# The down stage's row normalisation, moved from VectorE to GpSimd

### What does this kernel compute?

```python
def _layernorm(x, axis=-1, eps=1e-05):
    m = jnp.mean(x, axis=axis, keepdims=True)
    v = jnp.var(x, axis=axis, keepdims=True)
    return (x - m) / jnp.sqrt(v + eps)

# x: 8 batches of 512 rows of 256
x = x + cross_attention_0(_layernorm(x), ctx, ctx, mask, ...)
x = x + quantised_ffn(_layernorm(x), ...)            # up, silu * gate, down: the down stage ends here
x = x + cross_attention_1(_layernorm(x), ctx, ctx, ...)  # 16 heads; Q = _layernorm(x) @ W_q.T + b_q
x = x + recurrent_ffn(_layernorm(x), ...)
return x
```

### Which lines change?

GpSimd, which computes the reciprocal root `rs`, goes on to normalise the four tiles of the batch by it, with the operation that VectorE used; VectorE's function `normalise` and its call are gone. VectorE's `bn_aggr` overwrites `mv`, which GpSimd now reads for longer, so it waits for the normalisation of the batch before.

```diff
                 chain.link(last)
+                wait(dve, s["xn_done"], b)
                 for i in range(ST):
                     last = nc.vector.bn_aggr(mv[:, i, :], stats[:, i, :])
                 last.then_inc(s["ln_done"], 1)
-
-            def normalise(b):
-                dve.wait_ge(s["rs_done"], b + 1)
-                wait(dve, s["xt_full"], KC * b)
-                for i in range(ST):
-                    last = nc.vector.tensor_scalar(xn[:, i, :], x[:, b * ST + i, :], mv[:, i, 0:1], rs[:, i:i + 1],
-                                                   ALU.subtract, ALU.mult)
-                last.then_inc(s["xn_done"], 1)
...
                 if i + 2 < B:
                     clip(i + 2)
-                if i < B:
-                    normalise(i)
...
                 nc.gpsimd.tensor_tensor(rs[:, :], var_eps[:, :], m["minus_half"][:, :], ALU.pow)\
                     .then_inc(s["rs_done"], 1)
+                pool.wait_ge(s["rs_done"], i + 1)
+                wait(pool, s["xt_full"], KC * i)
+                for t in range(ST):
+                    last = nc.gpsimd.tensor_scalar(xn[:, t, :], x[:, i * ST + t, :], mv[:, t, 0:1], rs[:, t:t + 1],
+                                                   ALU.subtract, ALU.mult)
+                last.then_inc(s["xn_done"], 1)
```

### What did one profiled run look like?

One profiled execution on the slowest core, in us unless ns is written; L12 is line 12 of the kernel. 1 busy time (PEld: TensorE's weight loads), 2 busy tenths in 40 slices (PEclk: granted clock), 3 DMA queues, 4 the chain that ended last, 5 costly groups with the idle time before them and its releaser, 6 DMA issues. The chain is left out here.

```text
span 1164.1 us, 19913 instructions
## 1 busy us (share of the span) xinstructions
PE 969.4 (83%) x6610; PEld 609.8 (52%) x6610; DVE 845.5 (73%) x1712; ACT 674.1 (58%) x1161; POOL 294.4 (25%) x304
## 2 busy tenths in 40 slices
PE   1799999997377488579899999999999999999770
PEld 0688787776122255344444555545555455555550
DVE  5478888888599688587787686876868678680317
ACT  4355556564488686216666666666667566675222
POOL 3114445454323254260000111201111011110324
PEclk9999999999599689769999999999999999998995
DMA  7633333321010024421222112122121221200004
GB/s 219 204 114 105 104 103 103 106 92 56 18 36 27 28 62 133 137 69 48 56 68 68 49 54 62 41 68 53 50 68 51 53 61 49 61 3 1 1 1 148
DMA packets 76428, 82.35 MB, mean 71 GB/s; under 512 B 41152, under 2 KB 55360, under 8 KB 76352
## 3 DMA queue, kind: packets, MB, share of 16 engines
q1 hardware_dynamic: 74608, 79.20, 23.4%
q10 hardware_dynamic: 1744, 2.16, 0.6%
HBM read 54.34 MB, written 26.48 MB: 69 GB/s over the span
## 5 line engine op out<-in xcount | busy, mean ns | idle before, releaser
L1568 DVE TENSOR_REDUCE heads_minus_max<-banks 128x1 f32<-128x512 f32 x512 | 340.9, 687 | 131.4 <-PE banks L1728 128.7
L1480 ACT ACTIVATE heads_prob<-banks 128x512 f32<-128x512 f32 x512 | 293.9, 598 | 202.6 <-PE banks L1719 198.1
L1740 PE MATMUL banks<-heads_prob,heads_values 128*32 128x512 f32 x1024 | 139.7, 618 | 0.0
L1728 PE MATMUL banks<-k_stack,q_stack 48*128 48x512 f32 x256 | 113.7, 469 | 13.7 <-DMA heads_values<-v_scratch 9.4
L1728 PE MATMUL banks<-heads_k_stack,heads_q_stack 48*128 48x512 f32 x256 | 103.7, 440 | 7.0 <-DVE heads_minus_max L1568 6.8
L1719 PE MATMUL banks<-heads_q_stack,heads_k_stack 50*128 50x512 f32 x256 | 103.0, 436 | 6.0 <-ACT heads_prob L1480 5.9
L1719 PE MATMUL banks<-q_stack,k_stack 50*128 50x512 f32 x256 | 100.8, 430 | 4.6 <-ACT heads_prob L1480 4.5
L1697 PE MATMUL banks<-heads_x_parts,weights 64*128 64x512 f32 x576 | 91.4, 422 | 5.0 <-ACT heads_gate_g L1511 1.7
L1648 POOL TENSOR_TENSOR heads_gate_i<-heads_gate_i,heads_gate_g 128x1024 f32<-128x1024 f32 x8 | 19.1, 2387 | 299.6 <-ACT heads_gate_g L1511 299.6
L1697 PE MATMUL banks<-c_parts,weights 64*128 64x512 f32 x576 | 86.3, 403 | 0.0
L1719 PEld LDWEIGHTS banks<-q_stack,k_stack 50*128 50x128 f32 x256 | 45.5, 187 | 64.5 <-ACT heads_prob L1480 49.9
(11 more groups left out here) (250 smaller groups left out, 1937.9 us busy)
## 6 DMA issues: line engine op xcount, KB each, us to landing
mask_in<-in_mask SPq DMA_DIRECT2D x8, 1024.0 KB, 5.4
k_scratch<-attend_k SPq DMA_DIRECT2D x64, 128.0 KB
q_scratch<-h SPq DMA_DIRECT2D x32, 256.0 KB
v_scratch<-attend_v SPq DMA_DIRECT2D x32, 168.0 KB, 6.2
heads_values<-v_scratch SPq DMA_DIRECT2D x32, 168.0 KB
ctx_in<-in_ctxT SPq DMA_DIRECT2D x8, 512.0 KB, 6.2
x<-in_x SPq DMA_DIRECT2D x8, 512.0 KB, 5.9
k_stack<-k_scratch SPq DMA_DIRECT2D x32, 128.0 KB
```

The lines of the kernel that those rows point to most:

```text
L1480: nc.scalar.activation(prob[:, kc % 2, head, :], s2[st % 2], ACT.Exp, scale=0.25).then_inc(s["exp_done"], 1)
L1568: nc.vector.tensor_reduce(minus_max[:, tile, head:head + 1], s1[st % 2], AX_X, ALU.max, negate=True).then_inc(s["max_done"], 1)
L1728: nc.tensor.matmul(s1[st % 2], q_st[g][at, slot, tile * P:(tile + 1) * P], k_st[g][at, slot, :], start=True, stop=True).then_inc(s["s1_ful ...
L1740: last = nc.tensor.matmul(out_bank[32 * j:32 * j + 32, :], values[:, g, kc, VW * j:VW * j + 32], prob[:, kc % 2, j, :], start=(kc == 0), s ...
```

### What were the times without the change?

| | |
|---|---|
| median of 3 runs | 1170.8 us (1169.84 to 1175.01) |
| the profiled execution, its span | 1165.89 us, 1164.1 us |
| busy over the span: TensorE, VectorE, ScalarE, GpSimd | 83%, 73%, 58%, 25% |
| normalisation (line 1206), first and last start | 408.1 and 474.2 us |
| one batch of the down stage, 440.40 to 450.10 us: busy TensorE, VectorE, ScalarE, GpSimd | 7.45, 8.47, 8.77, 5.00 us |
| transposes of one batch on TensorE (line 1281, 8 of them) | start at 448.37, 1.09 us |
| high parts of x on ScalarE (line 1128, 2 of them) | start at 449.68, 1.08 us |

### What was predicted before the run?

The down stage was taken as bound by integers, queries' high and low parts, statistics and clip; about 1 us won over batches with a clip and about 1 us at the stage's end gave 1169 us, between 1165 and 1175.

### Did it help?

Change in run time: +1.7%.

The change makes the kernel slower: 1187.54 us (median of 6 runs, 1183.76 to 1198.48) against 1170.32 us of the kernel before, measured beside it, a ratio of 1.0168, 95% interval [1.0107, 1.023]. The forecast of 1169 us, with a range from 1165 to 1175 us, missed on the slow side.

A forecast was written before the change was run, and what follows sets the result against it.

The forecast's parts named there:

- the price of the pieces on GpSimd: Down stage, normalisation on GpSimd: four pieces of 128x256 should cost 1.3 to 1.8 us, near VectorE's 1.38 us.
- The rival: Down stage: scalars read per partition slow GpSimd's four pieces to 3.2 us, 9 us in eight batches, 1179 us; chance 0.10.
- what limits the stage when the pieces are short: Down stage: integers, queries' high and low parts, statistics and clip set the 9.70 us batch; 0.15 to 0.2 us winnable.
- the slack: Down stage, turned rows behind queries' high parts on ScalarE: normalisation has about 0.6 us spare, about 2 us in all.

### Why was the prediction wrong?

**The main cause.** GpSimd takes 4.85 us a batch for the normalisation that VectorE did in 1.38 us, and the ring of root, normalisation, turn, parts of `x`, statistics and root again, in which each step waits for the one before it, carries that through all eight batches. The stage grew from 75.05 to 100.31 us, and the kernel from 1170.32 to 1187.54 us, a ratio of 1.0168 [1.0107, 1.023]. Each piece is long because it subtracts and multiplies. With a minimum and a maximum in place of the subtraction and the product, at the same place and with the same waits, the four pieces took 1.50 us, the stage 72.87 us, and the kernel was not to be told from the one before (ratio 1.0023 [0.9987, 1.0059]).

**The step that failed: the price of the pieces on GpSimd.** The prediction put four pieces of 128x256 at 1.3 to 1.8 us. It took the price from a one-input operation on 128x1024 in the feed-forward phase, 1039 ns. Engine, shape class and number of inputs agreed, but that row is a minimum and a maximum, and this one a subtraction and a product. With minimum and maximum the estimate holds (403 ns a piece, 1.50 us together). With subtraction and product by constants a piece takes 1071 ns, and the two scalars read per partition bring it to 1224 ns, 4.85 us for the four. The prediction let the normalisation grow to about 2 us before it would hold the ring; the true price is 2.85 us beyond that, about 23 us in eight batches, and the stage grew by 25.3 us. So the size of this one term carries the miss, with a smaller part from TensorE's lower clock, below. The Trainium skill, page "GPSIMD Engine Reference", section "4.1 Engine selection", calls one-input elementwise work on GpSimd "roughly line-rate" and two-input work about twice as slow as VectorE. Here the minimum and maximum, with 403 ns, fit the first half of it, while the normalisation, with one tile as its input, took 3.0 times VectorE's 408 ns; the measurement decides.

**The rival had the right result for the wrong reason, and too small a one.** The prediction named slow GpSimd as the strongest way to a slower kernel and gave it 1179 us and one chance in ten, with the scalars read per partition as its reason and 791 ns a piece as its price. The scalars cost 76 and 77 ns of 1224 ns. A piece is 821 ns longer than one of minimum and maximum by constants; the other 668 ns are the operations'. The price was 1.5 times the rival's.

**Right: what limits the stage when the pieces are short.** The prediction said that the 2.5 us a batch freed on VectorE would not come back, since a ring of integers, high and low parts, statistics and clip holds neither the root nor the normalisation, and that 0.15 to 0.2 us a batch and about 2 us in all were to be won. With the short pieces of minimum and maximum a batch took 9.48 us against 9.70 us, and the stage 2.2 us less. These are one trace each, and no trace of the kernel before was taken on the chip of the short pieces. In the kernel's time so small a gain can't be seen.

**Right: the slack.** The prediction let the normalisation grow to about 2 us before it would hold the ring. That shows in batches where the eight transposes that turn the rows took 1.09 us (granted TensorE clock 0.96 to 1.00); from their start to that of the next batch's is one batch. These are two neighbours with minimum and maximum in place of the operations, then two with the product alone:

```profile
430.15 1.09 PE L1278 MATMUL banks<-ident,ffn_down_xn 128*128 128x128 f32 x8 [2.03 <-POOL ffn_down_xn L1247]
...
439.63 1.09 PE L1278 MATMUL banks<-ident,ffn_down_xn 128*128 128x128 f32 x8 [2.04 <-POOL ffn_down_xn L1247]
```

```profile
447.33 1.09 PE L1277 MATMUL banks<-ident,ffn_down_xn 128*128 128x128 f32 x8 [3.49 <-POOL ffn_down_xn L1247]
...
458.27 1.09 PE L1277 MATMUL banks<-ident,ffn_down_xn 128*128 128x128 f32 x8 [3.49 <-POOL ffn_down_xn L1247]
```

With pieces of 1.50 us together a batch takes 9.48 us, with 3.64 us it takes 10.94 us: 2.14 us more of pieces lengthen the batch by 1.46 us only. The difference, 0.68 us, is slack, so the ring is held from about 2.2 us of pieces on. Beyond it the ring passes the length on one for one: such batches took 11.47 us with 4.18 us of pieces (subtraction and product by constants) and 11.82 us with 4.52 us (one constant, one scalar read per partition).

### What carries over to other kernels?

Price a move to GpSimd from a row with the same operation, not only the same shape and number of inputs: here a minimum and maximum took 403 ns, and a subtraction and product on the same tile 1071 ns. Then follow where the moved work lies: time freed on the busiest engine is worth only what the ring behind it gives back (0.22 us of 2.5 us a batch), while work that gets longer inside a ring is, once it has used up the slack, paid in full in each turn.

### What did the runs show of the hardware that was not expected?

- GpSimd's time depends on the arithmetic. For 256 columns of one input: minimum and maximum 403 ns, one product or one subtraction with a scalar per partition 927 ns, both 1147 ns with one such scalar and 1224 ns with two. Columns of subtraction and product cost 3.4 ns each (432 ns for 128 more); those of minimum and maximum 0.83 ns, from 403 ns for 256 and 1039 ns for 1024. What in GpSimd makes a subtraction or a product the longer one is not shown.
- TensorE's clock was lower in the emptier stage, and that came on top. The granted clock was 0.92 of full speed in the stage before (400 to 482 us, TensorE busy for 62.0 us of it) and 0.81 after (400 to 507 us, busy for 69.8 us). With subtraction and product by constants the same eight transposes took 1.94 us in one batch, at a granted clock of 0.52, so nearly all of it at the level of 1.2 GHz, and 1.09 us in the next, at 1.00, the level of 2.4 GHz; the batches took 12.15 and 11.48 us. TensorE had stood idle for over 2 us ahead of both, so these rows don't show what decides the level. They are TensorE's and ScalarE's there:

```profile
430.72 2.86 ACT L1117 ACTIVATE h<-h,ffn_down_round_c 128x3072 bf16<-128x3072 f32 x1 [0.46 <-DVE h L1181]
...
436.17 1.94 PE L1278 MATMUL banks<-ident,ffn_down_xn 128*128 128x128 f32 x8 [2.54 <-POOL ffn_down_xn L1247]
...
442.87 2.86 ACT L1117 ACTIVATE h<-h,ffn_down_round_c 128x3072 bf16<-128x3072 f32 x1 [0.35 <-DVE h L1181]
...
448.33 1.09 PE L1278 MATMUL banks<-ident,ffn_down_xn 128*128 128x128 f32 x8 [3.14 <-POOL ffn_down_xn L1247]
...
454.35 2.86 ACT L1117 ACTIVATE h<-h,ffn_down_round_c 128x3072 bf16<-128x3072 f32 x1 [0.45 <-DVE h L1181]
```

  As the transposes stand in the ring, the 0.67 us between the two batches are about what the lower clock costs there. In the changed kernel a batch with transposes of 1.97 us took 12.87 us, and one with transposes of 1.22 us took 12.16 us.
- GpSimd's sum of four columns, which adds eps to the variance, takes 1.62 us beside VectorE's clip and 0.20 us without it, in both kernels; it ends with the clip (457.36 and 457.31 us in the batch after the change). The Trainium skill, page "GPSIMD Engine Reference", section "8. Key points", says that GpSimd shares its interfaces to the on-chip memory SBUF with VectorE, with contention when a VectorE instruction runs in a two-port mode or has two inputs from SBUF. The trace agrees in that this sum waits out the clip; the mode in which the clip runs stands in no trace. The normalisation's pieces, which run beside other work of VectorE, show no contention (1220 to 1230 ns).
